# First attention layer of a four-layer graph network: masks as packed signs, in strips of 1024 rows

### What does this kernel compute?

```python
h = input @ W
e = leaky_relu((h @ a_src)[:, None] + (h @ a_dst)[None, :], negative_slope=0.2)
valid = (adj > 0) & (h.sum(axis=1) != 0)[None, :]
att = softmax(where(valid, e, NEG), axis=1);  att = where(valid, att, 0.0)
L = valid.sum(axis=1)
top = att.max(axis=1)
attention = where(att >= 1e-4, att, 0.0) * L[:, None]
attention = where((top > 1e-4)[:, None], attention, 0.0)
h_prime = attention @ h
x = layernorm(x + elu(h + h_prime))
```

### Which lines change?

Layer 1 gets a function of its own, in 8 strips of 1024 rows (two halves of 512). ScalarE writes both masks as signs, on rows that no mask has touched, as FP8 bytes of +1 or -1 (`signs`, `keeps`). VectorE then takes four tiles at once as 32-bit words, shifts right by 3 and ANDs with the mask (`masked`), so that a negative sign leaves one bit where the mask byte is set. `lifted_scores` and the sigmoid are gone. VectorE makes the last one of every eight `keep` tiles, and in the first strip 24 of the 64 `above` tiles, with a `tensor_scalar`. The transposed features go through HBM (`xt_rows`) to make room. The mask is loaded twice, in pieces of 8 tiles, once for each pass. Loops are written out. Layers 2 and 3 keep their function, less the branches for layer 1.

```diff
+H = 2
+W = H * CI          # 1024 rows
+S = N // W          # 8 strips
+GT = 4
+NGR = T // GT
+MT = 8
+ML = T // MT
+AS = 3
+US = 3
+SHIFT = 3
+OWN_SIGNS = NGR // 2 * 3
...
+def threshold_layer(nc, W1, a_src, a_dst, mask_t, xt_rows, X, stats, rstd, ident, sel):
...
+            def denominators(c, g):
+                n = c * NGR + g
+                pe.wait_ge(above_made, n + 1)
+                pe.wait_ge(den_in[n // 2 % 2], 16 * (n // 4 + 1))
...
+                for pair in range(GT // 2):
+                    for h in range(H):
+                        for i in range(2 * pair, 2 * pair + 2):
+                            j = g * GT + i
+                            at = 64 * (i % 2)
+                            nc.tensor.matmul(den_ps[at:at + 8, h, :], kg[:, j, :], above[:, n % AS, h, i, :],
+                                             start=(j < 2), stop=(j >= T - 2), skip_group_check=True)
+                            last = nc.tensor.matmul(den_ps[at + 32:at + 40, h, :], km[:, j, :], den_m[:, n // 2 % 2, h, j % MT, :],
+                                                    start=(j < 2), stop=(j >= T - 2), skip_group_check=True)
+                last.then_inc(den_fed, 1)
...
+                    n = c * T + j
+                    pe.wait_ge(w_made, n + 1)
+                    for h in range(H):
+                        last = nc.tensor.matmul(acc[:, h, :], GX[:, j, :], w[:, n % WR1, h, :], start=(j == 0), stop=(j == T - 1))
+                    last.then_inc(w_used, 1)
...
+            def signs(c, g):
...
+                    act.wait_ge(den_fed, n - AS + 1)
+                for i in range(GT - (0 if c else 1 + g % 2)):
+                    j = g * GT + i
+                    nc.scalar.activation(above[:, n % AS, :, i, :], qb[:, c % 2, :, :], ACT.Sign, bias=nd[:, j:j + 1], scale=-1.0, saturate=False).then_inc(signs_made, 1)
+            def keeps(c, g):
...
+                    act.wait_ge(w_made, GT * (n - US + 1))
+                for i in range(GT - g % 2):
+                    j = g * GT + i
+                    nc.scalar.activation(u[:, n % US, :, i, :], ell[:, c % 2, :, :], ACT.Sign, bias=ndd[:, j:j + 1], saturate=False).then_inc(keeps_made, 1)
...
+            def masked(to, m):
+                return nc.vector.scalar_tensor_tensor(out=to, in0=to, scalar=SHIFT, in1=m, op0=ALU.logical_shift_right, op1=ALU.bitwise_and)
+            words = lambda ap: ap.rearrange("p h i n -> p h (i n)").bitcast(I32)
...
+            def keep_here(c, g):
...
+                nc.vector.tensor_scalar(u[:, n % US, :, GT - 1, :], ell[:, c % 2, :, :], dd[:, j:j + 1], 1.0, ALU.is_gt, ALU.subtract, saturate=False).then_inc(own_keeps, 1)
...
+                masked(words(u[:, n % US, :, :, :]), words(keep_m[:, n // 2 % 2, :, half, :])).then_inc(kept, 1)
...
+            for c in range(S):
+                for j in range(T):
...
+                    if j % GT == 0:
+                        dve.wait_ge(kept, n // GT + 1)
+                    if n >= WR1:
+                        dve.wait_ge(w_used, n - WR1 + 1)
+                    nc.vector.scalar_tensor_tensor(out=w[:, n % WR1, :, :], in0=qb[:, c % 2, :, :], scalar=E[:, j:j + 1], in1=u[:, n // GT % US, :, j % GT, :],
+                                                   op0=ALU.max, op1=ALU.mult).then_inc(w_made, 1)
...
-            def lifted_scores(c, b, j):
...
-                nc.tensor.matmul(out[:, :], three[:, :], parts[:, :], start=True, stop=False)
-                nc.tensor.matmul(out[:, :], lift[:, :], m[:, b, j, :], start=False, stop=True).then_inc(lifted, 1)
...
-                        nc.vector.scalar_tensor_tensor(out=u[:, j % 4, :], in0=theta[:, b, :], scalar=E[:, j:j + 1], in1=m[:, b, j, :],
-                                                       op0=ALU.is_le, op1=ALU.mult, saturate=False).then_inc(u_made, 1)
```

More of the change, by code:

```diff
@@ L54 @@
 QJ = T // 4
[L55 to L58, removed]
 LN_EXP = "natural_log_exp_and_others"
-STEPS_SET = "sigmoid_and_others"
 WR = 8
[L62 to L68, removed]
+WR1 = 6
+H = 2
+W = H * CI
+S = N // W
+KC = W // P
+GT = 4
[5 more added lines that the diff above has]
+SHIFT = 3
+SCALE = 2.0 ** 5
+OWN_SIGNS = NGR // 2 * 3
 NORM = 8
@@ L73 @@
 GXP = 8
[L74 to L77, removed]
 def hold(eng, sem, value):
@@ L89 @@
 SEMS = []
[L92 to L111, removed]
 class Phase:
@@ L870, in attention_layer @@
+def attention_layer(nc, layer, W, a_src, a_dst, mask_t, X, nohas, stats, rstd, ident, lastrow, row_scores, out=None):
+    fresh = layer == 2
     with ExitStack() as ctx:
         sb = lambda n, s, d: ctx.enter_context(nc.sbuf_tensor(f"{n}_{layer}", s, d))
-        names = [0]
         def sem(n):
-            names[0] += 1
             return SEMS[0](f"{n}_{layer}")
@@ L880, in attention_layer @@
         Wn = sb("Wn", [P, F], F32)
-        Wa = None if cut else sb("Wa", [P, F + 1], F32)
+        Wa = sb("Wa", [P, F + 1], F32)
         Urep = sb("Urep", [P, P], F32)
-        dm = sb("dm", [P, 2], F32)
-        D = sb("D", [P, 2], F32)
-        nb = sb("nb", [P, 3], F32)
+        dm = sb("dm", [P, 1], F32)
+        D = sb("D", [P, 1], F32)
+        nb = sb("nb", [P, 2], F32)
         E = sb("E", [P, T], F32)
@@ L888, in attention_layer @@
         zc = sb("zc", [P, 1], F32)
[L889 to L900, removed]
+        zrep = sb("zrep", [P, P], F32)
+        mean_w = sb("mean_w", [P, F], F32)
+        cm = sb("cm", [P, P], F32)
         bn = sb("bn", [P, TC, 6], F32)
@@ L942, in _ @@
                         load_mask(sp, b, b, k)
[L943 to L946, removed]
+                sp.wait_ge(sd_rows, 1)
+                sp.dma_start(row_scores.rearrange("(t p) -> t p", p=P), turned_scores[:, :]).then_inc(sd_out, 16)
+                sp.wait_ge(sd_out, 16)
             @block.gpsimd
@@ L960, in weights @@
                     nc.tensor.matmul(banks[5][:, 0:3], WT[:, :], A3[:, :], start=True, stop=True).then_inc(u_ps, 1)
-                    if not cut:
-                        pe.wait_ge(cm_sb, 1)
-                        nc.tensor.matmul(banks[7][:, 0:F], cm[:, :], Wn[:, :], start=True, stop=True).then_inc(wa_ps, 1)
+                    pe.wait_ge(cm_sb, 1)
+                    nc.tensor.matmul(banks[7][:, 0:F], cm[:, :], Wn[:, :], start=True, stop=True).then_inc(wa_ps, 1)
                     pe.wait_ge(u_sb, 2)
@@ L997, in _ @@
                 last.then_inc(sd_ps, 1)
[L998 to L1002, removed]
+                pe.wait_ge(mean_sb, 1)
+                nc.tensor.matmul(banks[4][:, 0:F], zrep[:, :], Wn[:, :], start=True, stop=True).then_inc(mean_ps, 1)
+                pe.wait_ge(sd_sb, 1)
+                nc.tensor.transpose(banks[7][0:T, 0:P], sdh[:, :, 0], ident[:, :]).then_inc(sd_turned, 1)
             @block.scalar
@@ L1056, in _ @@
                         normalise(g)
[L1057 to L1061, removed]
+                dve.wait_ge(ev, NG)
+                s.do(nc.vector.tensor_reduce(zc[:, :], XT[:, :], axis=AXX, op=ALU.add))
+                s.do(nc.vector.tensor_scalar(zrep[:, :], zc[:, 0:1].to_broadcast([P, P]), 1.0 / N, None, ALU.mult))
+                dve.sem_inc(mean_sb, 1)
                 dve.wait_ge(sd_ps, 1)
@@ L1070, in _ @@
-                nc.vector.tensor_reduce(dm[:, 0:1], sdh[:, :, 1], axis=AXX, op=ALU.max).then_inc(dm_sb, 1)
+                nc.vector.tensor_reduce(dm[:, :], sdh[:, :, 1], axis=AXX, op=ALU.max).then_inc(dm_sb, 1)
                 dve.wait_ge(d_all, 1)
-                for k, r in enumerate((-0.8, -0.2, -1.0)):
+                for k, r in enumerate((-0.8, -0.2)):
                     s.did(nc.vector.tensor_scalar(nb[:, k:k + 1], D[:, 0:1], r, None, ALU.mult))
-                if cut:
-                    s.did(nc.vector.tensor_scalar(zcol[:, :], sdh[:, :, 0], D[:, 0:1], 0.0, ALU.add, ALU.max))
@@ L1076, in _ @@
                 s.settle()
                 dve.sem_inc(nb_sb, 1)
[L1078 to L1094, removed]
-                        if k < 2:
-                            s.do(nc.vector.tensor_tensor(out=rest[:, :], in0=rest[:, :], in1=colparts[:, 0:T, k], op=ALU.subtract))
-                    s.settle()
-                    v = sdh[:, :, 2]
-                    s.do(nc.vector.tensor_scalar(v, v, 0.0, None, ALU.not_equal))
-                    s.did(nc.vector.tensor_tensor(out=G[:, :], in0=G[:, :], in1=v, op=ALU.mult))
-                    s.did(nc.vector.tensor_tensor(out=B[:, :], in0=B[:, :], in1=v, op=ALU.mult))
-                    s.settle()
@@ L1103, in _ @@
-                if cut:
-                    s.do(nc.vector.memset(dest["tiny"][:, :], TINY))
-                    s.do(nc.vector.memset(dest["kg"][:, :, :], 0.0))
-                    s.do(nc.vector.memset(dest["km"][:, :, :], 0.0))
-                    for src, at, out in ((B, 0, "km"), (G, 3, "km")):
-                        s.do(nc.vector.tensor_copy(rest[:, :], src[:, :]))
-                        for k in range(3):
-                            part = dest[out][:, :, at + k]
```

(202 more changed lines are left out.)

753 lines of the change are left out of this document (510 added, 243 removed).

### Where does the old version spend its time?

One profiled execution on the slowest core, in us unless ns is written; L12 is line 12 of the kernel. 1 busy time (PEld: TensorE's weight loads), 2 busy tenths in 40 slices (PEclk: granted clock), 3 DMA queues, 4 the chain that ended last, 5 costly groups with the idle time before them and its releaser, 6 DMA issues. The chain is left out here.

```text
span 5833.8 us, 79888 instructions
## 1 busy us (share of the span) xinstructions
PE 4973.9 (85%) x24050; PEld 2353.4 (40%) x24159; DVE 4815.6 (83%) x8933; ACT 1971.0 (34%) x2773; POOL 1213.0 (21%) x1383
## 2 busy tenths in 40 slices
PE   4777676667677666899999999989999998999999
PEld 3333333333333333344444444434444445444444
DVE  6676666676676677899999999998999996999998
ACT  3444444444444442555555555510000001000000
POOL 5555444454454542000000000000000000000000
PEclk6888888888888887999999999999999998999999
DMA  7555555555555552011111111002222212222211
GB/s 265 187 193 188 184 193 176 186 188 189 184 187 186 178 166 83 30 44 44 44 44 44 44 44 44 30 37 83 81 79 81 77 52 77 80 89 73 97 67 36
DMA packets 153847, 635.17 MB, mean 109 GB/s; under 512 B 29872, under 2 KB 38576, under 8 KB 96112
## 3 DMA queue, kind: packets, MB, share of 16 engines
q1 hardware_dynamic: 82912, 490.51, 24.1%
q0 software_dynamic: 33744, 73.21, 4.2%
q10 hardware_dynamic: 36864, 67.13, 3.3%
HBM read 559.29 MB, written 75.63 MB: 109 GB/s over the span
## 5 line engine op out<-in xcount | busy, mean ns | idle before, releaser
L1388 PE MATMUL bank<-w,GX 128*128 128x512 f32 x6144 | 2762.9, 597 | 20.4 <-DVE w L1640 15.6
L1388 PEld LDWEIGHTS bank<-w,GX 128*128 128x128 f32 x6144 | 1151.1, 190 | 1360.9 <-issue 1310.2
L1656 DVE SCALAR_TENSOR_TENSOR w<-q,E,m 128x512 f32<-128x512 f32 x2048 | 1472.6, 760 | 130.3 <-PE bank L1388 39.1
L376 POOL DMA_INDIRECT ring<-x_ext,idx x1051 | 1030.7, 981 | 1086.9 <-DVE X L637 333.8
L625 DVE TENSOR_TENSOR top<-top,sums 128x1024 f32<-128x1024 f32 x484 | 589.9, 1219 | 639.8 <-remote 375.1
L527 PE MATMUL sums<-lone,xs 128*128 128x512 fp8e4 x3000 | 850.9, 426 | 289.7 <-DVE top L625 195.9
L450 ACT ACTIVATE stage<-tp 128x1024 fp8e4<-128x1024 uint16 x512 | 523.7, 1024 | 1073.3 <-remote 627.8
L1640 DVE SCALAR_TENSOR_TENSOR w<-q,E,u 128x512 f32<-128x512 f32 x1024 | 761.1, 745 | 31.8 <-PE bank L1388 30.5
L1629 DVE SCALAR_TENSOR_TENSOR u<-theta,E,m 128x512 fp8e4<-128x512 f32 x1024 | 766.1, 749 | 8.6 <-DVE w L1640 3.7
L1460 ACT ACTIVATE above<-bank,offset 128x512 fp8e4<-128x512 f32 x932 | 593.2, 683 | 531.5 <-PE bank L1316 531.1
L527 PEld LDWEIGHTS sums<-lone,xs 128*128 128x128 bf16 x3000 | 294.6, 106 | 813.9 <-issue 604.5
(11 more groups left out here) (237 smaller groups left out, 3021.1 us busy)
## 6 DMA issues: line engine op xcount, KB each, us to landing
adjb<-in_adj SPq DMA_DIRECT2D x256, 1024.0 KB
m<-mask_t SPq DMA_DIRECT2D x192, 1024.0 KB, 4.9
mask_t<-stage ACTq DMA_DIRECT2D x256, 256.0 KB
ring<-x_ext,idx POOLq DMA_INDIRECT x1051
z<-row_scores SPq DMA_DIRECT2D x30, 256.0 KB, 5.0
out<-X SPq DMA_DIRECT2D x16, 256.0 KB, 2.4
Wn<-in_L_gnn_W SPq DMA_DIRECT2D x3, 64.0 KB, 1.9
A<-in_L_gnn_a SPq DMA_DIRECT2D x6, 0.5 KB, 2.5
```

The costliest lines, as they stand in the source:

```text
L376: pool.indirect_dma_start(ring[:, s, :], None, x_ext, bass.IndirectOffsetOnAxis(ap=idx[:, k, s:s + 1], axis=0)).then_inc(done, 16)
L1388: last = nc.tensor.matmul(acc[b][:, :], GX[:, j, :], w[:, j % WR, :], start=(j == 0), stop=(j == T - 1))
L1656: nc.vector.scalar_tensor_tensor(out=w[:, j % WR, :], in0=q, scalar=E[:, j:j + 1], in1=m[:, b, j, :], op0=ALU.max, op1=ALU.mult).then_inc( ...
```

### What were the times without the change?

| | before |
|---|---|
| median of 3 runs | 5301.23 us (5296.34 to 5317.98) |
| span of the profiled execution | 5833.8 us |
| mean granted clock of TensorE in it | 0.934 |
| TensorE matmul busy | 4973.9 us (85%) |
| VectorE busy | 4815.6 us (83%) |
| ScalarE busy | 1971.0 us (34%) |
| GpSimd busy | 1213.0 us (21%) |

### What was expected?

It took TensorE, VectorE and ScalarE as all nearly full in layer 1, at 2.25 us a tile; 1541 us less 1123 and 25 saves 393 us, giving about 4905 us, range 4825 to 5010 us.

### Faster or slower?

Change in run time: -7.1%.

| | before | after |
|---|---|---|
| median | 5298.78 us (5289.75 to 5317.98, 4 runs) | 4916.91 us (4916.46 to 4937.51, 4 runs) |
| ratio | 1 | 0.9289, 95% interval 0.9264 to 0.9313 |
| first transposition of layer 1 to first lifted or signed mask | 55.2 us | 41.8 us |
| first mask to first product w | 40.7 us | 62.4 us |
| first to last product w of layer 1 | 1540.5 us | 1139.0 us |

The kernel is 382 us faster, and layer 1 in the traces is 379 us shorter. All of it is in the stretch between the first and the last product w: 401.5 us less there, 22.3 us more in the other three together. Those 22.3 us are 21.7 and 14.0 us more from the first mask to the first w and behind the last w, and 13.4 us less in front of the first mask.

A forecast was written before the change was run, and what follows sets the result against it.

The forecast's parts named there:

- TensorE and VectorE are both full in the kernel before: Layer 1 before the change: TensorE busy 195.7 and VectorE 192.4 of 200 us, with ScalarE half idle.
- ScalarE has room for the signs: 1.875 for each tile at 1.02 us: Layer 1 after the change: ScalarE's signs for each tile of 1024 rows, plus about 0.13 us, take 2.05 us.
- VectorE 2.1 to 2.2 us for a tile: Layer 1 after the change: VectorE's product w, masks, own keeps and strip's end for one tile of 1024 rows.
- TensorE 2.0 to 2.3 us: Layer 1 after the change: f32 product 1.65 us a tile, denominator matmuls at most 0.52, the rest 0.1.
- All three are nearly full and none can catch up, so 2.25 us: Layer 1 after the change: estimated time for each tile, as no engine can catch up after a stall.
- The seven strips 1008 us, the last 115, the ends 25 more: Layer 1: 7 strips of 64 tiles, the last without a first pass beside it, and both ends twice as long.
- the 1123 forecast: Layer 1's stretch of products w after the change: 1123 us, against 1541 us before.
- the 393 us forecast: Saving in layer 1, all on the path: 1541 - 1123 - 25 = 393 us.
- The way to end slower: Layer 1's chain doesn't overlap: 3.3 us a tile, about 5450 us; chance of slower by over 0.5% is 0.03.

### Why the prediction came out right

The main cause of the 382 us is that the change took work from two engines at once, and the runs on the kernel before show that both were needed. In the kernel before, layer 1 ran against TensorE's wall, at 3.01 us for each tile of 1024 rows, with VectorE's wall just behind it, and the change lowered both. With one of the two matmuls of each lifted score removed, the kernel before ran 61 us faster and VectorE was then busy 496 of 500 us, at 2.90 us for a tile. With half of VectorE's compare-and-mask work removed it ran only 8 us faster. With both removed it ran 139 us faster, twice the sum of the two. These cuts are smaller than the change's, so they show the mechanism and not its full size. The change takes out all the lifted scores, and on VectorE replaces an f32 instruction for each mask tile by one that masks four bytes in a 32-bit element. A tile then takes 2.23 us over the whole stretch, (2977.0 - 1838.0) / 512, and layer 1 is 379 us shorter. The 32-bit packing carries much of it: on 16-bit words, with nothing else changed, the kernel after took 5111.7 us, which gives back 195 of the 382 us.

Point by point:

- *TensorE and VectorE are both full in the kernel before.* This held, with an order that the prediction didn't give: TensorE first, VectorE 4% behind.
- *ScalarE has room for the signs: 1.875 for each tile at 1.02 us.* The term was slightly under-sized. A sign, whose bias comes from memory, took 1.141 us by itself, and in an unbroken run of seven, 7.38 us long, one started each (7.38 - 1.14) / 6 = 1.04 us. The 1.02 came from an instruction that reads PSUM and has no such bias. All of ScalarE's work came to 132.3 / 64 = 2.07 us for a tile, against 2.05 forecast. The Trainium skill (ScalarE: Activation LUTs, section "What ACT_TABLE_LOAD costs") gives 280 ns + 0.833 ns for each element with a pointer bias, from which 1.13 us is the estimate for 1024 elements, and an overlap of 93 ns back to back; the trace agrees with 1.141 and 1.04.
- *VectorE 2.1 to 2.2 us for a tile.* Over-sized: 123.8 us busy for 64 tiles is 1.93. A product w of 1.28 us and a mask of 1.22 were as forecast or a little longer, but they overlap their neighbours by some 0.1 us, and the keeps that VectorE makes itself took 0.75 us in place of 1.22.
- *TensorE 2.0 to 2.3 us.* The profile shows 138.4 / 64 = 2.16, inside the bounds, but TensorE didn't set the pace: with an eighth of its product with w left out, 13 us of its time in each strip, the strip was 1.5 us shorter.
- *All three are nearly full and none can catch up, so 2.25 us.* The figure was near (147.1 / 64 = 2.30 in the seven full strips), in part by luck, as the reason was only partly right: VectorE had more room than forecast, TensorE's time hardly counted, and the waits at the turn from one strip to the next stood in the sum only as an allowance for stalls, without a source. What fills a strip is ScalarE: 132.3 us of work and about 15 us, 0.23 us for a tile, in which it waits, mostly at the turn, for the chain of sums and limits and for the last product. With the eight keeps that VectorE makes in each strip given to ScalarE, 8.3 us of work, a strip took 4.5 us longer and the kernel 30 us: part of the added work filled what had been waiting. No run took work from ScalarE or shortened the chain, so what either would give back isn't shown.
- *The seven strips 1008 us, the last 115, the ends 25 more.* The seven took 1029.6 us and the last about 116, counted from the copy that makes the first strip's limits. From first to last product w it was 1139.0 us, 16 more than the 1123 forecast; that is the gap between the 393 us forecast and the 379 us found in layer 1, less about 3 us of the ends. The ends' 22.3 us are near 25 by luck: the first pass of the first strip went from 40.7 to 62.4 us, half as long again and not twice, the last strip's end took 14.0 us more, and the setup in front of the first mask got 13.4 us shorter, which the prediction didn't have.
- *The way to end slower, with sign, mask, product and matmul one after the other at 3.3 us.* It didn't happen: VectorE, ScalarE and TensorE were busy 84, 90 and 94% of a strip, so they overlapped.

### What carries over to other kernels?

When two engines read nearly full, take a little off each, alone and together, before a rewrite: here 61 and 8 us alone became 139 together, and a rewrite for one of them would have met the other's wall. A mask held in bytes can be applied with a shift and an AND on 32-bit elements, four entries in one; in this instruction VectorE's time went by the number of elements and not by their width, 1.22 us for 1024 of 32 bits and 2.29 us for 2048 of 16. Once the balance has moved, look at the engine that was idle: what fills a strip now is ScalarE's signs and the chain at its turn, which comes 8 times with strips of 1024 rows and came 16 times with chunks of 512. What the fewer turns are worth by themselves, no run measured.

### What did the runs show of the hardware?

- VectorE's shift-and-AND gained next to nothing for an element from a narrower type: 1.22 us for 1024 int32 elements, 2.29 us for 2048 uint16 elements, with both inputs in SBUF. The 1024 elements more cost 1.07 us, 1.04 ns each.
- The `tensor_scalar` that compares f32 and writes FP8, 1024 elements and one tensor input, took 0.75 us, less than 1024 times that 1.04 ns. The Trainium skill (VectorE: DVE Perf Modes, section "What auto-detection actually checks") has the engine take its mode 2×_2P when a single source and the destination are in SBUF and their outermost sizes are both even or equal, as they are here; 0.75 against 1.22 us agrees with a faster mode, and no row says which one ran.
- GpSimd's small products slowed down beside a full VectorE. In the kernel before with one matmul of each lifted score removed, VectorE was busy 99%, and GpSimd's product of 128x4 numbers took 12.0 us by the median; with half the compare-and-mask left out instead, VectorE at 81%, it took 0.2. In the kernel before, VectorE at 96%, it took 0.74. The Trainium skill (SBUF — State Buffer, section "Who interferes with whom") has a VectorE instruction with two SBUF inputs contend with GpSimd's reads; these rows agree, though no run isolates the cause. In the kernel after, GpSimd's part of the turn was the 2.1 us wait in front of the logarithm.

The rows of the kernel before and of that with one matmul less, over the whole span, and the row of the kernel with half the compares, from 2400 to 2900 us:

```profile
L1245 POOL TENSOR_TENSOR den<-den,qcol x16: 448/743/785, 2370.1 to 3813.8; 128x4 f32<-128x4 f32 x16
```

```profile
L1245 POOL TENSOR_TENSOR den<-den,qcol x16: 187/12018/13043, 1821.0 to 3201.7; 128x4 f32<-128x4 f32 x16
```

```profile
L1245 POOL TENSOR_TENSOR den<-den,qcol 128x4 f32<-128x4 f32 x6 | 1.2, 207 | 211.7 <-ACT den L1469 211.7
```
